# Joining each attention block with its cross-attention block, moving two products in the rounds, and refining the reciprocal roots of the normalisations

## The chip, the cores and the metric

The kernel runs on one core of a Trainium2 chip. The metric is the time of one execution on the device, in microseconds: the median of three runs. The core has five engines that work through queues of their own and wait for each other by semaphores: PE (TensorE, matrix products into PSUM, whose eight banks are called by name below), ScalarE (ACT), VectorE (DVE), GpSimd (POOL), and SP (SyncE), which here issues the transfers. A TensorE clock granted at 1.00 is 2.4 GHz, at 0.50 it is 1.2 GHz.

## What is computed

A decoder of two layers on 16 batch rows of 112 tokens with 256 features, and a context of 375 rows of 128 features for each batch row. Each of the six parts adds to x what it makes of the normalised x:

```python
def _layernorm(x, axis=-1, eps=1e-05):
    m = jnp.mean(x, axis=axis, keepdims=True)
    v = jnp.var(x, axis=axis, keepdims=True)
    return (x - m) / jnp.sqrt(v + eps)
...
    x = x + _L0_attn_ref(_layernorm(x, axis=-1), ...)
    x = x + _L0_xattn_ref(_layernorm(x, axis=-1), ctx_512, ctx_512, ...)
    x = x + _L0_ffn_ref(_layernorm(x, axis=-1), ...)
    x = x + _L1_attn_ref(_layernorm(x, axis=-1), ...)
    x = x + _L1_xattn_ref(_layernorm(x, axis=-1), ctx_512, ...)
    x = x + _L1_ffn_ref(_layernorm(x, axis=-1), ...)
```

Layer 0's first part is a causal attention of 16 heads on lines (Pluecker coordinates of pairs of points); layer 1's is a linear attention of 8 heads with rotary positions, a convolution of the values over 5 tokens and a gate. The second part of both layers is a cross attention of 16 heads of 16 features: softmax(q k / 4) v over the 375 context rows, then an output product. The third part is a mixture of 8 experts of width 1024, of which a token takes two in layer 0 and one in layer 1; its router takes 8 logits a token from the normalised x. All of it is in float32.

## The kernel before, in words

The program is a row of blocks: line attention (L225), cross attention (L577), route (L1504), experts (L1704), then linear attention (L1099), cross attention, route and experts again. Each block owns its tiles, PSUM banks and semaphores, and ends with a barrier of all engines (`Phase.close`, L79 to L82). A "row" or block b below is one batch row: 112 tokens on the partitions. Every engine's order is written out by hand as a loop over steps t, in which a call is guarded by the batch row that it serves.

**Line attention.** PE projects a row to points and values, turns the lines, makes the scores, the values product (L284, 16 matmuls over all heads), the turn of the result (L350), the turn of the normalised result (L326) and the output product (L332). GpSimd takes the reciprocal length of each line by a power (L571, 112x32, once per row), and every four rows the reciprocal root of the variance (L542 ff.).

**Cross attention.** A batch row has eight rounds (slots 0 to 7), each for two heads, and `round_of` (L713) does two things that belong to different rows:
- scores of a pair that comes five rounds or more ahead (`ahead`, L639): query rows x keys, 112 x 375 in each of the two banks bsc (L704). VectorE takes their maximum over the keys (L975) into mx. The next pair's scores go into the same banks and wait for that maximum (in the fill they alternate with bp);
- shifted scores of the current pair (L710): keys x queries, three blocks of 125 keys, into the two banks bp. ScalarE takes their exponential (L892) into p. The maximum comes in through the product: row j of the turned queries qT holds minus the maximum, against a row of ones in the keys.

Between the rounds stand PE's other products. `values` (L753, 12 matmuls) multiplies the exponentials of two rounds with the context values and gathers them in bank bo. `queries` (L792), `x_turn` (L761), `context_values` (L804, three a row) and `shift_turn` (L810, the turn of the maxima) use bank bx; `keys` (L785, two halves a row), the second of the context values, `row_turn` and `logits` (the router's) use bank bk; `u_turn` (L816), `out_turn` and `out_product` use bm. A product into a bank waits for the copy that empties it: the keys' first half, for example, waits for the logits' copy by VectorE:

```python
            def keys(b, m):
                if m == 0:
                    reused(pe, k_copied, 2 * b)
                    reused(pe, lg_set, b - 4)
```

The keys and queries that PE makes have their heads beside each other; SP spreads them by transfers to 32 partitions a head (`spread_k`, `spread_q`, L645 ff.), and `spread_nm` (L671) writes the turned maxima into qT. A row's first shifted score waits for these four transfers of the maxima. VectorE also adds the output product to x (`finish`, L1007), takes its statistics, and normalises the row again for the router (`second_norm`, L1017), behind GpSimd's reciprocal root (L1090 an addition, L1092 a power). `row_logits` (L1034) adds the router's bias.

The loop over t begins at -3: the fill. Then rounds without shifted scores run: eleven rounds of scores alone, two pairs of banks in turn, with identity products (L697) between them that nothing reads; five or nine more stand behind the queries of row 0. Before the loop, `row_scales` (L167) takes the reciprocal roots of all 16 rows. In the last ten rounds there are no scores left that lie ahead, and the shifted products alone go through bp.

**Route and experts.** VectorE and GpSimd sort the tokens by expert, PE counts and locates them by products (L1504 ff.). Then PE works through tiles of 128 tokens: a turn (L1791), the first product with W1 (L1803), the second with W2 (L1814). Rows and weights come by gathering transfers of GpSimd.

**Linear attention.** GpSimd takes each row's reciprocal root as soon as its statistics are there (`row_scale`, L1452), PE makes queries, keys and values, and the loop over the rows ends with three steps in which only rests of the last rows are left.

## Time and the profile before

| what | value |
|---|---|
| median of three runs | 1477.61 us (1465.64 to 1478.43) |
| the profiled execution | 1464.74 us |
| its span | 1463.0 us |
| mean granted TensorE clock | 0.921 |
| PE busy | 1291.2 us (88%) |
| PE weight loads (beside PE) | 1030.9 us (70%) |
| VectorE busy | 701.8 us (48%) |
| ScalarE busy | 558.0 us (38%) |
| GpSimd busy | 444.7 us (30%) |

The profile is one execution. Its span goes from the first to the last instruction that counts; 1.74 us lie around it. A busy share is a mean over stages with different limits, so the stages are read apart. The cross attention of layer 0 begins at 152.7 us and its rounds with shifted scores at 182.6; route begins at 483.4, the experts at 512.5, the linear attention at 777.6, the second cross attention at 932.8, its rounds with shifted scores at 963.9, and the second route at 1254.8. In rows of the timeline the columns are the start in us, the duration, the engine, the operation and what it reads and writes; what follows is the wait ahead of it and what ended that wait.

### The profile page before, as it was taken

Reading aid. Unit: us, or ns where it says so; the run is one execution under the profiler, and the core shown is the slowest. Engines: PE = TensorE matmul, PEld = TensorE weight load, DVE = VectorE, ACT = ScalarE, POOL = GpSimd, SP = SyncE. Lnnn points to the kernel's source line nnn. Section 1 sums busy time; section 2 is a strip of 40 time slices with the busy share of each in tenths; the row PEclk is TensorE's granted clock in tenths of the full one; section 3 lists DMA queues with packets and bytes.
Section 4 is the critical chain, followed back from the end, with each engine's and each line's share of the span. In section 5 each row is a group of like instructions: output and inputs, shape, how many; then the busy total and the mean of one; then the engine's idle time right before and its main releaser. Section 6 shows DMA issues by size and latency. Waiting matters only on the chain. (4 is left out here: it accounts for less than half of the span.)

```text
span 1463.0 us, 34595 instructions
## 1 busy us (share of the span) xinstructions
PE 1291.2 (88%) x13568; PEld 1030.9 (70%) x13568; DVE 701.8 (48%) x1744; ACT 558.0 (38%) x1246; POOL 444.7 (30%) x654
## 2 busy tenths in 40 slices
PE   5998899999998299999994999789999998559996
PEld 2666467777776199999993777567777776459996
DVE  4785445655551612222222999545555552322222
ACT  2777145555553022222221555135555553112221
POOL 5985300000000246666543221200000000135662
PEclk9999799999996589999997999799999997579998
DMA  7000111111110379999973000011111110279994
GB/s 242 2 2 2 24 30 37 40 36 37 41 32 7 133 270 336 344 344 345 329 293 105 1 1 1 15 32 40 45 43 43 42 43 23 79 207 344 362 362 149
DMA packets 61355, 177.89 MB, mean 122 GB/s; under 512 B 20608, under 2 KB 41953, under 8 KB 46756
## 3 DMA queue, kind: packets, MB, share of 16 engines
q0 software_dynamic: 22176, 141.55, 27.0%
q1 hardware_dynamic: 39044, 34.46, 9.2%
q8 instruction: 95, 1.56, 0.4%
q14 instruction: 40, 0.33, 0.1%
HBM read 147.62 MB, written 12.85 MB: 110 GB/s over the span
## 5 line engine op out<-in xcount | busy, mean ns | idle before, releaser
L975 DVE TENSOR_REDUCE xa_mx<-xa_ps_s 112x2 f32<-112x750 f32 x246 | 231.5, 941 | 214.6 <-PE xa_ps_s L704 211.3
L892 ACT ACTIVATE xa_p<-xa_ps_p 125x672 f32<-125x672 f32 x256 | 187.2, 731 | 243.7 <-PE xa_ps_p L710 243.7
L710 PEld LDWEIGHTS xa_ps_p<-xa_qT,xa_kT 32*125 32x125 f32 x3072 | 201.8, 193 | 98.5 <-ACT xa_p L892 66.4
L710 PE MATMUL xa_ps_p<-xa_qT,xa_kT 32*125 32x112 f32 x3072 | 246.3, 293 | 27.0 <-DVE xa_mx L975 10.4
L704 PE MATMUL xa_ps_s<-xa_kT,xa_qT 32*112 32x375 f32 x984 | 221.2, 526 | 0.8 <-DMA xa_qT<-xa_qU 0.8
L1803 PEld LDWEIGHTS ex_ps_h<-ex_xT,ew_w 128*128 128x128 f32 x1792 | 212.9, 195 | 4.8 <-issue 2.0
L1803 PE MATMUL ex_ps_h<-ex_xT,ew_w 128*128 128x128 f32 x1792 | 213.4, 278 | 1.3 <-ACT ex_xT L1833 1.3
L1814 PE MATMUL ex_ps_y<-ew_w,ex_hT 128*128 128x256 f32 x896 | 202.7, 379 | 0.0
L1814 PEld LDWEIGHTS ex_ps_y<-ew_w,ex_hT 128*128 128x128 f32 x896 | 165.9, 190 | 20.2
L1837 ACT ACTIVATE ex_hT<-ex_ps_h,ew_w 128x128 f32<-128x128 f32 x224 | 70.1, 364 | 281.6 <-PE ex_ps_h L1803 281.6
L1849 DVE TENSOR_SCALAR ex_hT<-ex_ps_h,ew_w 128x128 f32<-128x128 f32 x224 | 68.2, 346 | 161.7 <-PE ex_ps_h L1803 161.7
L1090 POOL TENSOR_SCALAR rstd<-mv 112x1 f32<-112x1 f32 x32 | 7.1, 221 | 421.8 <-DVE mv L1015 421.8
L753 PE MATMUL xa_ps_o<-xa_p,xa_v 125*17 125x112 f32 x3072 | 104.5, 272 | 0.0
L571 POOL TENSOR_TENSOR line_inv<-line_ss,nhalf 112x32 f32<-112x32 f32 x16 | 87.6, 5477 | 9.4 <-DVE line_ss L476 9.3
L753 PEld LDWEIGHTS xa_ps_o<-xa_p,xa_v 125*17 125x17 f32 x3072 | 69.5, 100 | 15.0 <-issue 1.6
L785 PE MATMUL xa_ps_k<-cT,wk_x 128*128 128x375 f32 x128 | 59.0, 544 | 15.2 <-DVE lg L1038 10.9
L704 PEld LDWEIGHTS xa_ps_s<-xa_kT,xa_qT 32*112 32x112 f32 x984 | 67.9, 171 | 3.6 <-issue 1.7
L1868 DVE TENSOR_TENSOR ex_y<-ex_ps_y,ew_w 128x256 f32<-128x256 f32 x35 | 14.9, 424 | 109.5 <-PE ex_ps_y L1814 86.5
L1095 POOL TENSOR_TENSOR x<-x,crow 112x256 f32<-112x256 f32 x16 | 11.6, 726 | 178.4 <-DVE xa_xn L178 178.4
L1740 POOL DMA_INDIRECT ex_xg<-xn,ex_now x56 | 55.7, 994 | 23.1 <-issue 21.3
L903 ACT ACTIVATE xa_kU<-xa_ps_k,bk_x 128x375 f32<-128x375 f32 x64 | 36.7, 574 | 42.3 <-PE xa_ps_k L785 42.2
L1833 ACT ACTIVATE ex_xT<-ex_ps_t 128x256 f32<-128x256 f32 x56 | 21.5, 384 | 79.2 <-PE ex_ps_t L1791 79.2
(304 smaller groups left out, 1981.6 us busy)
## 6 DMA issues: line engine op xcount, KB each, us to landing
xa_kT<-xa_kU SPq DMA_DIRECT2D x128, 93.8 KB, 2.2
xa_qT<-xa_qU SPq DMA_DIRECT2D x64, 56.0 KB
xn<-xa_x SPq DMA_DIRECT2D x32, 112.0 KB, 2.1
lin_yg<-ys SPq DMA_DIRECT2D x16, 224.0 KB, 5.1
cT<-in_ctxT SPq DMA_DIRECT2D x4, 750.0 KB, 8.2
xa_qT<-xa_nmT SPq DMA_DIRECT2D x128, 1.8 KB
x<-in_x SPq DMA_DIRECT2D x4, 448.0 KB, 6.1
xn<-x SPq DMA_DIRECT2D x16, 112.0 KB, 2.1
```

Source lines behind the costliest of these rows:

```text
L571: pool.tensor_tensor(inv[:, b % 2], ss[:, b % 2], g.nhalf[:, :], ALU.pow).then_inc(inv_done, 1)
L704: return pe.matmul(score_banks(b, pair)[0:S, i, 0:CL], qT[r:r + 32, b % RB, n, :], kT[r:r + 32, b % RB, n, :], start=True, stop=True)
L710: return pe.matmul(bp[0:CT, i, c * S:(c + 1) * S], kT[r:r + 32, b % RB, n, c * CT:(c + 1) * CT], qT[r:r + 32, b % RB, n, :], start=True, s ...
L753: last = pe.matmul(bo[32 * j:32 * j + HD + 1, n * S:(n + 1) * S], vb[:, b % VB, c, 4 * n + j, :], p[slot % 4][:, j % 2, c * S:(c + 1) * S] ...
L785: pe.matmul(bk[:, 0:CL], g.wk_x[:, layer, m * P:(m + 1) * P], g.cT[:, b, :], start=True, stop=True).then_inc(k_made, 1)
L892: act.activation(p[slot % 4][:, :, :], bp[0:CT, :, 0:NC3 * S], ACT.Exp).then_inc(exped, 1)
L975: dve.tensor_reduce(mx[:, b % 2, j:j + 2, n], score_banks(b, pair)[0:S, :, 0:CL], AX, ALU.max).then_inc(maxed, 1)
L1740: pool.indirect_dma_start(xg[:, slot, :], None, xn_dram, bass.IndirectOffsetOnAxis(ap=now[:, slot, 0:1], axis=0)) \
L1803: last = pe.matmul(bh[k][:, (j % 2) * SLOTS:(j % 2 + 1) * SLOTS], w[:, u, (1 - c) * FF + j * P:(1 - c) * FF + (j + 1) * P], xT[:, 1 - c, : ...
L1814: last = pe.matmul(by[u % 2][:, 0:D], hT[:, u % 2, j, :], w[:, u, 2 * FF + FJ + j * D:2 * FF + FJ + (j + 1) * D], start=(j == 0), stop=(j ...
L1837: last = act.activation(hT[:, u % 2, 2 * k + i, :], bh[k][:, i * SLOTS:(i + 1) * SLOTS], ACT.Relu, bias=bias(u, 2 * k + i))
L1849: last = dve.tensor_scalar(hT[:, u % 2, 2 * k + i, :], bh[k][:, i * SLOTS:(i + 1) * SLOTS], bias(u, 2 * k + i), 0.0, ALU.add, ALU.max)
```

## The change

A class `Cross` takes the place of `cross_attention`. It holds the cross block's tiles, semaphores and steps, and two functions, `line_and_cross` and `linear_and_cross`, issue an attention block's steps and the cross block's within one program block, without the barrier between them. All eight banks are one PSUM tensor there, and the cross block takes over the attention block's banks one by one, each behind a wait for its last reader. In detail:

1. The fill's work (turns, queries, keys, bias rows, the rows' scales and first scores) stands in the last two or three steps of the line and of the linear loop, and the last rows of those loops stand between the first scores. The identity products of the fill are gone. The cross block's reciprocal roots are taken in groups of four rows, the first of them within the attention loop.
2. The logits go to bank bm instead of bk. The keys' first half then waits for the copy of the turned row (x2_t) and not for the logits' copy; `finish` waits for the logits of the row before.
3. The keys' second half moves from behind the sixth round to behind the fourth; the third context product from behind the fifth to behind the sixth; the second one from behind the fourth to behind the fifth, with other banks. SP issues the second half's transfers ahead of those of the maxima.
4. In the last ten rounds the shifted products alternate between the banks bsc and bp, and the last values product moves ahead of the output product before the last.
5. `reciprocal_root` forms each reciprocal root of the normalisations in six steps of GpSimd instead of two: after the power r of the variance v it multiplies r by 1.5 - 0.5 v r r.
6. Seven identity products stand behind the locating products of route, nine ahead of the experts' products.
7. The first memsets of the cross block run at the start of the attention block; GpSimd's tables stand behind the line loop.

```diff
+def reciprocal_root(pool, g, rows, s_rstd, n):
...
+    pool.tensor_tensor(r, var, g.nhalf[:, 0:n4], ALU.pow).then_inc(s_rstd, 1)
+    pool.wait_ge(s_rstd, ROOT * n + 2)
+    pool.tensor_tensor(t, r, var, ALU.mult).then_inc(s_rstd, 1)
+    pool.wait_ge(s_rstd, ROOT * n + 3)
+    pool.tensor_tensor(t, t, r, ALU.mult).then_inc(s_rstd, 1)
+    pool.wait_ge(s_rstd, ROOT * n + 4)
+    pool.tensor_scalar(t, t, -0.5, 1.5, ALU.mult, ALU.add).then_inc(s_rstd, 1)
+    pool.wait_ge(s_rstd, ROOT * n + 5)
+    pool.tensor_tensor(r, r, t, ALU.mult).then_inc(s_rstd, 1)
...
+                if t == NB - 1:
+                    values(t, 3)
+                if on(t - 1):
+                    out_product(t - 1)
...
+    def shifted_banks(self, b, pair):
+
+        r = self.PAIRS * b + pair
+        return self.bsc if r >= self.LAST and (r - self.LAST) % 2 == 0 else self.bp
...
+                r = PAIRS * t + slot
+                if r == c.LAST:
+                    pe.wait_ge(c.maxed, PAIRS * NB)
+                    reused(pe, c.exped, r - 1)
+                else:
+                    reused(pe, c.exped, r if r < c.LAST else r - 1)
...
+                last = pe.matmul(bm[0:S, D:D + NE], c.x2T[:, n, :], g.wr[:, layer, n, :], start=(n == 0), stop=(n == 1))
...
+                reused(pe, c.k_copied, 2 * b)
+                reused(pe, c.x2_t, b - 4)
...
+                round_of(t, 3)
+                if on(t + 1):
+                    context_values(t + 1, 0)
+                if on(t + 2):
+                    keys(t + 2, 1)
+                round_of(t, 4)
...
+                round_of(t, 5)
+                if on(t + 1):
+                    context_values(t + 1, 2)
+                    shift_turn(t + 1)
...
+            u_turn(NB - 2)
+            values(NB - 1)
+            cs.context_values(0, 0)
+            pe.wait_ge(rooted, 2 * NB)
+            cs.first_round(0, 0)
+            ao_turn(NB - 2)
+            cs.first_round(0, 1)
+            out_product(NB - 2)
...
+                if b in (10, 14):
+                    pool.wait_ge(x_stats, 2 * (b - 6))
+                    cs.group_scale((b - 10) // 4)
...
+            pe.wait_ge(x_t, NB)
+            cs.x_turn(0)
+            inverse_spread(NB - 2)
+            keys_values(NB - 1)
+            q_turn(NB - 1)
+            cs.queries(0)
...
+            out_product(NB - 2)
+            cs.keys(0, 0)
+            numerators(NB - 1)
+            cs.keys(0, 1)
...
+                if t == NB:
+                    cs.q_copy(0)
+                    cs.bias_copies()
...
+            for _ in range(7):
+                pe.matmul(br[:, 0:P], g.ident[:, :], g.ident[:, :], start=True, stop=True)
...
+            for _ in range(9):
+                pe.matmul(bh[0][:, 0:P], g.ident[:, :], g.ident[:, :], start=True, stop=True)
```

PE where the line block ends and the cross block begins, before. L326 is the turn of the normalised result, L332 the output product, L350 the turn of the result; L785 and the lines behind it are the cross block's keys, row turn, queries, bias rows, identity products (L699) and first scores (L704):

```order
L350 MATMUL line_ps_b<-ident,line_uT 112x128 x4
L326 MATMUL line_ps_b<-ident,line_ao 128x112 x2
L332 MATMUL line_ps_b<-wo_l,line_aoT 112x256 x2
L272 UNCONDITIONAL_BRANCH
L695 UNCONDITIONAL_BRANCH
L785 MATMUL xa_ps_k<-cT,wk_x 128x375
L761 MATMUL xa_ps_x<-ident,xa_xn 128x112 x2
L792 MATMUL xa_ps_x<-xa_xT,wq_x 128x112 x4
L834 MATMUL xa_ps_m<-wo_x,bvb 112x256 x2
L835 MATMUL xa_ps_m<-rows,ones 112x256
L836 MATMUL xa_ps_m<-br,ones 112x8
L699 MATMUL xa_ps_p<-ident 128x128 x5
```

After the change, PE from the scores of the line block's last row on. L893 is the line block's values product, L925 its scores, L939 its output product, L957 and L933 its turns; L474 are keys, L481 queries, L493 a context product and L377 first scores of the cross block:

```order
L925 MATMUL line_ps_all<-line_lqT,line_lkT 112x112 x16
L481 MATMUL line_ps_all<-xa_xT,wq_x 128x112 x4
L474 MATMUL line_ps_all<-cT,wk_x 128x375
L939 MATMUL line_ps_all<-wo_l,line_aoT 112x256 x2
L957 MATMUL line_ps_all<-ident,line_uT 112x128 x4
L893 MATMUL line_ps_all<-line_e,line_v 17x112 x16
L493 MATMUL line_ps_all<-wv_x,cT 125x256
L377 MATMUL line_ps_all<-xa_kT,xa_qT 112x375 x2
L933 MATMUL line_ps_all<-ident,line_ao 128x112 x2
L377 MATMUL line_ps_all<-xa_kT,xa_qT 112x375 x2
L939 MATMUL line_ps_all<-wo_l,line_aoT 112x256 x2
```

The last output products, which stood ahead of two branches, now stand behind and between the cross block's first scores, and keys and queries ahead of the line block's last scores and values.

PE from behind the fourth round of a batch row to the end of the sixth and what follows it, before. L710 are shifted scores, L704 scores, L753 values, L804 context products, L785 keys and L810 the turn of the maxima:

```order
L804 MATMUL xa_ps_x<-wv_x,cT 125x256
L804 MATMUL xa_ps_k<-wv_x,cT 125x256
L710 MATMUL xa_ps_p<-xa_qT,xa_kT 125x112 x2
L704 MATMUL xa_ps_s<-xa_kT,xa_qT 112x375 x2
L710 MATMUL xa_ps_p<-xa_qT,xa_kT 125x112 x4
L753 MATMUL xa_ps_o<-xa_p,xa_v 17x112 x12
L804 MATMUL xa_ps_x<-wv_x,cT 125x256
L710 MATMUL xa_ps_p<-xa_qT,xa_kT 125x112 x2
L704 MATMUL xa_ps_s<-xa_kT,xa_qT 112x375 x2
L710 MATMUL xa_ps_p<-xa_qT,xa_kT 125x112 x4
L785 MATMUL xa_ps_k<-cT,wk_x 128x375
L810 MATMUL xa_ps_x<-ident,xa_nm 16x112
```

The same place after the change, with shifted scores at L383, scores at L377, values at L434, context products at L493, keys at L474 and the turn of the maxima at L499:

```order
L493 MATMUL line_ps_all<-wv_x,cT 125x256
L474 MATMUL line_ps_all<-cT,wk_x 128x375
L383 MATMUL line_ps_all<-xa_qT,xa_kT 125x112 x2
L377 MATMUL line_ps_all<-xa_kT,xa_qT 112x375 x2
L383 MATMUL line_ps_all<-xa_qT,xa_kT 125x112 x4
L434 MATMUL line_ps_all<-xa_p,xa_v 17x112 x12
L493 MATMUL line_ps_all<-wv_x,cT 125x256
L383 MATMUL line_ps_all<-xa_qT,xa_kT 125x112 x2
L377 MATMUL line_ps_all<-xa_kT,xa_qT 112x375 x2
L383 MATMUL line_ps_all<-xa_qT,xa_kT 125x112 x4
L493 MATMUL line_ps_all<-wv_x,cT 125x256
L499 MATMUL line_ps_all<-ident,xa_nm 16x112
```

The keys went up by two rounds, into the place of the second context product, and the two later context products went down by one round each.

SP's transfers for one step of the loop, before (keys at L653, zeros and queries at L662 and L664, the turned maxima at L671, the stored row at L676):

```order
L653 DMA xa_kT<-xa_kU 64x375 x2
L662 DMA xa_qT<-xa_zeros 4x448
L664 DMA xa_qT<-xa_qU 64x2x112 x2
L671 DMA xa_qT<-xa_nmT 1x4x112 x4
L653 DMA xa_kT<-xa_kU 64x375 x2
L676 DMA xn<-xa_x 112x256
```

And after the change (keys at L324, zeros and queries at L331 and L333, maxima at L340, the stored row at L345):

```order
L324 DMA xa_kT<-xa_kU 64x375 x2
L331 DMA xa_qT<-xa_zeros 4x448
L333 DMA xa_qT<-xa_qU 64x2x112 x2
L324 DMA xa_kT<-xa_kU 64x375 x2
L340 DMA xa_qT<-xa_nmT 1x4x112 x4
L345 DMA xn<-xa_x 112x256
```

The second transfer of the keys went ahead of the four transfers of the maxima.

## Rows read from the trace of the kernel before

**Rows 1.** Stages: us, PE, PEld, DVE, ACT, POOL busy, PEclk, DMA, GB/s

```profile
152.70:182.60 29.90, 26.47 (x124) 14.70 (x124) 15.65 (x25) 4.75 (x12) 12.44 (x24) 0.84 0.13 29
...
182.60:442.10 259.50, 244.54 (x3768) 183.70 (x3768) 149.06 (x251) 135.33 (x255) 19.77 (x39) 0.99 0.15 36
442.10:469.20 27.10, 23.84 (x276) 18.96 (x276) 2.11 (x7) 10.41 (x18) 0.79 (x2) 0.67 0.04 10
...
918.30:932.80 14.50, 7.82 (x30) 5.55 (x30) 8.92 (x32) 2.45 (x8) 0.00 (x0) 0.63 0.00 0
...
1225.20:1254.80 29.60, 27.11 (x262) 21.46 (x261) 2.11 (x7) 9.29 (x15) 0.77 (x2) 0.51 0.06 17
```

**Rows 2.** Waits of PE in layer 0's rounds: total us, times, longest

```profile
PE xa_ps_k L785 <- DVE lg L1038: 5.5, 11, 0.5
...
PE xa_ps_p L710 <- issue: 1.7, 2, 0.9
```

**Rows 3.** Timeline around rounds one to three; last two of layer 1

```profile
379.80 0.73 ACT L892 ACTIVATE xa_p<-xa_ps_p 125x672 f32<-125x672 f32 x1 [1.37 <-PE xa_ps_p L710]
...
380.87 0.87 PE L785 MATMUL xa_ps_k<-cT,wk_x 128*128 128x375 f32 x2 [0.50 <-DVE lg L1038]
...
382.70 0.73 ACT L892 ACTIVATE xa_p<-xa_ps_p 125x672 f32<-125x672 f32 x1 [0.35 <-PE xa_ps_p L710]
...
384.74 0.73 ACT L892 ACTIVATE xa_p<-xa_ps_p 125x672 f32<-125x672 f32 x1 [1.30 <-PE xa_ps_p L710]
...
983.68 0.73 ACT L892 ACTIVATE xa_p<-xa_ps_p 125x672 f32<-125x672 f32 x1 [1.10 <-PE xa_ps_p L710]
...
986.05 0.73 ACT L892 ACTIVATE xa_p<-xa_ps_p 125x672 f32<-125x672 f32 x1 [0.36 <-PE xa_ps_p L710]
```

**Rows 4.** Timeline from the line block to the first shifted score

```profile
142.04 0.96 PE L284 MATMUL line_ps_b<-line_e,line_v 112*17 112x112 f32 x32 [1.25 <-ACT line_e L415]
...
163.63 0.94 DVE L975 TENSOR_REDUCE xa_mx<-xa_ps_s 112x2 f32<-112x750 f32 x1 [1.64 <-PE xa_ps_s L704]
...
170.23 1.04 PE L792 MATMUL xa_ps_x<-xa_xT,wq_x 128*128 128x112 f32 x8
...
176.45 0.17 DVE L997 TENSOR_SCALAR xa_nm<-xa_mx 112x16 f32<-112x16 f32 x1
...
182.59 0.55 PE L710 MATMUL xa_ps_p<-xa_qT,xa_kT 32*125 32x112 f32 x2 [1.68 <-DMA xa_qT<-xa_nmT]
```

**Rows 5.** Timeline from the linear block to the first shifted score

```profile
917.59 0.68 PE L1219 MATMUL lin_ps_nd<-lin_qT,lin_kv 128*128 128x112 f32 x4
...
943.97 0.89 PE L704 MATMUL xa_ps_s<-xa_kT,xa_qT 32*112 32x375 f32 x4 [0.84 <-DMA xa_qT<-xa_qU]
...
945.11 0.80 PE L785 MATMUL xa_ps_k<-cT,wk_x 128*128 128x375 f32 x2
...
963.86 0.55 PE L710 MATMUL xa_ps_p<-xa_qT,xa_kT 32*125 32x112 f32 x2 [1.68 <-DMA xa_qT<-xa_nmT]
```

**Rows 6.** Timeline of the last ten rounds, two shifted products

```profile
442.12 0.91 PE L710 MATMUL xa_ps_p<-xa_qT,xa_kT 32*125 32x112 f32 x12
...
451.60 1.60 PE L710 MATMUL xa_ps_p<-xa_qT,xa_kT 32*125 32x112 f32 x12 [0.83 <-ACT xa_p L892]
```

**Rows 7.** Timeline of GpSimd and what waits for it, three places

```profile
112.63 5.50 POOL L571 TENSOR_TENSOR line_inv<-line_ss,nhalf 112x32 f32<-112x32 f32 x1 [0.90 <-DVE line_ss L476]
...
480.68 0.41 DVE L178 TENSOR_SCALAR xa_x<-x,mv,rstd 112x256 f32<-112x256 f32 x1 [1.00 <-POOL rstd L1092]
...
788.33 0.19 POOL L1458 TENSOR_TENSOR lin_shift<-mv,rstd 112x1 f32<-112x1 f32 x1
...
788.61 0.24 POOL L1460 TENSOR_SCALAR lin_shift<-lin_shift 112x1 f32<-112x1 f32 x1
```

**Rows 8.** First expert tile in the timeline; a later one in the chain

```profile
513.89 6.45 PE L1803 MATMUL ex_ps_h<-ex_xT,ew_w 128*128 128x128 f32 x32 [0.65 <-ACT ex_xT L1833]
...
1314.15 3.57 PE ex_ps_h L1803 x32
```

1224 lines of the change are left out of this document (714 added, 510 removed).

## The prediction, made before the changed kernel was run

> **What bounds the kernel now.** I read the stages first: busy time, granted clock and DMA share from one boundary to the next [rows 1]. The reader is to see that PE is busy for 244.54 of the 259.50 us of layer 0's rounds at a clock of 0.99, and that the stretches around them are poor: 29.90 us before the rounds (a barrier, then eleven rounds of first scores alone) and 27.10 and 29.60 us for the last ten rounds, at 0.67 and 0.51. So there are three places to look at: the rounds, what comes before them, what comes behind them. Next I read the waits of PE within the rounds [rows 2], then a piece of the timeline around one such wait [rows 3], then the timeline from the end of the line block to the first shifted score [rows 4], the same for the linear block [rows 5], the last ten rounds [rows 6], GpSimd's short operations on the row scales [rows 7], and the first expert tile beside a later one [rows 8].
>
> In the rounds the step is set by a loop and not by one engine's work: scores on PE, their maximum on VectorE (0.94 us, [rows 4]), then the next scores into the same bank. A plain round takes 2.04 us (the exponentials at 382.70 and 384.74, [rows 3]). PE's other work goes into that loop's gap, and costs only where it is longer than the gap, or waits.
>
> **The sum, part by part**, against the profiled execution: 1464.74 us, of which the span is 1463.0. The median of the three runs is 1477.61, 12.9 above it; one of the three, 1465.64, stands at it.
>
> *Line block joined to the cross block, layer 0.* Today the last values product of the line block starts at 142.04 and the first shifted score at 182.59 [rows 4]: 40.5 us with a barrier and a fill between. Behind the change PE does the fill's opening work inside the line block's last two steps: four halves of the keys at 0.80 [rows 5], two queries at 1.04 [rows 4], and two row turns and the bias rows, which I set at 2 from the queries' eight records in 1.04. That is 3.2 + 2.1 + 2 = 7.3 us. Much of it would lie in PE's waits for the exponentials (1.25 us before the product at 142.04), but each piece also stands in front of the scores that the next exponentials need, so I charge all of it. The values product then ends at 142.04 + 0.96 + 7.3 = 150.3, and with a context product (0.5) and a pair of first scores (0.89, [rows 5]) the first maximum starts at 151.7, where it now starts at 163.63. From there to the row shifts it is 12.8 us today (163.63 to 176.45), and from the shifts to the first shifted score 6.1 (176.45 to 182.59, which ends on the shifts' transfers). The 12.8 hold eight maxima, 7.5; the other 5.3 are waits and small copies, in whose place the line block's last two rows come. I let these take between 3.9 and the 5.3. The turn of the shifts no longer queues behind a keys half, so the 6.1 may become 5.1. Taken as they are the two stretches give 170.6, at their short ends 168.2; I take 169.4. **−13.2** (−17 if the inserted work hides, −4 if PE runs the fill at half clock).
>
> *Linear block joined, layer 1.* PE ends the last full step at 918.27, the first scores come at 943.97 and the first shifted score at 963.86 [rows 5]. Ahead of the first scores the joined order has the linear block's own rest (PE busy for 7.82 us at a clock of 0.63 behind 918.30, [rows 1], so 4.9 at the upper clock), 6 us of keys, queries and turns, and 2.4 us of waits that I allow, as VectorE takes the queries' copy and the bias copies before it divides. So the scores start at 931.6, the maximum at 932.5, the shifts 11.8 and the first shifted score another 5.6 us later: 949.9. **−14.0** (−18 to −6).
>
> *Logits in another bank.* The keys' first half now waits for the logits' copy, because both use one bank: 5.5 us in eleven waits in layer 0 [rows 2], the same row stands for layer 1's rounds, and the step from 379.80 to 382.70 is 2.90 [rows 3]. What is late when the wait goes? Layer 1's early blocks, which have no logits yet, show it: 983.68 to 986.05, 2.37, set by values and keys on PE [rows 3]. So 0.53 × 11 = 5.8 per layer. The finish gets a new wait for the logits of the row before, which were made a block earlier: nothing.
>
> *Keys' second half behind round four.* It leaves the place behind the sixth round, and meets a context product there. The round is then between a plain one, 2.04, and one with values and keys, 2.37; a context product is one matmul where values are twelve, so I take 2.18: +0.14 in 14 blocks, 2.0 per layer. In return the second half's transfer no longer queues behind the four shift transfers on SP; PE's two waits of 1.7 us in all in layer 0 [rows 2] go. Together **−5.5** in layer 0 and **−3.8** in layer 1 (−13 to +2 for both; the loss if the copies of three context products, now in two banks, hold up the turn of the shifts).
>
> *Last ten rounds.* Today each shifted product waits for the exponential before it, as there is one bank pair; the freed score banks now alternate with it. At 2.4 GHz such a product takes 0.91, at 1.2 GHz 1.60 with a wait of 0.83 for ScalarE [rows 6]. With PE never waiting, its work is what remains: busy times scaled by the granted clock, 23.84 × 0.67 = 16.0 and 27.11 × 0.51 = 13.8 [rows 1], so about 15 us at 2.4 GHz and 27 at 1.2. PE then runs nearly without a gap, as in the rounds, so I take two thirds of the way to the upper clock: 19.5. 27.1 − 19.5 and 29.6 − 19.5: **−7.6 and −10.1** (−27 to −2 for both).
>
> *Newton step.* Four more short operations in a chain. Two neighbours of that kind start 0.28 apart [rows 7], so 1.1 us a chain. In the rounds the normalised row is wanted three rounds later: hidden. In the line block GpSimd is the nearest engine to the bound, and has 0.90 us free ahead of its long root of 5.50 in each step [rows 7]; three steps get the chain, two a whole new one of some 2.5 us for the cross block's first rows. The first three fit but for 0.2; of the other two I take it that VectorE, which needs the long root a step later, absorbs the rest: nothing, at most 3. Behind the last row it is bare, VectorE waits 1.00 us for the root there [rows 7]: +1.1 a layer, and 0.4 a layer since the last output product but one now waits behind the last values: **+3.0** (0 to +5). At the start of the linear block two chains stand ahead of the first queries and keys: **+2.2** (1.1 to 3.3).
>
> *Identity products ahead of the experts.* PE waits for the gathered rows anyway, so sixteen products a layer cost nothing; without that cover they would cost some 4 us (0.13 for a record of the queries, [rows 4], twice that at half clock). The first tile's products take 6.45 us at half clock against 3.57 later [rows 8]; I give back 1 us of it per layer: **−2** (−5.8 to +4).
>
> Sum: −13.2 − 14.0 − 5.5 − 3.8 − 7.6 − 10.1 + 3.0 + 2.2 − 2.0 = −51.0, 1413.7 for an execution like the profiled one. As two of three runs lie 12.9 higher and no view says why, I add a third of that: **1418**.
>
> **A rule weighed against the rows.** The fill loses its identity products, which kept PE occupied between the scores. In the rounds, where PE also changes banks at each step, the clock stayed at 0.99; in the last ten rounds, with waits of 0.83, it fell to 0.51 [rows 1, 6]. The Trainium skill, page "TensorE: Matmul & The Clock Gate", section "A second HAM failure mode: psum-queue depth-cycling", says that a kernel which cycles through PSUM banks can leave PE idle so often between groups that its clock swings between the two levels. By that rule the new fills and last rounds would run at 1.2 GHz, the first rival's 1443; the trace agrees with it in the last rounds and not in the rounds themselves.
>
> **Rivals.**
> - *Half clock around the rounds.* The last ten rounds stay at 27 us (a gain of 2.7 and not 17.7), and each fill loses 5 us of its join: 1413.7 + 25 + 4 = 1443. For it: rows 1's 0.51. Against: PE's waits there are what the change removes.
> - *The joins are tighter than drawn.* VectorE or ScalarE, in order, holds the line block's last rows behind the cross block's copies; both joins end at the weak side, +17: 1435. For it: ScalarE has a keys' copy right ahead of the last exponentials. Against: the fill's VectorE work is under 12 us either way.
> - *Better.* Both joins and both ends at the good side, −22: 1396.
> - *Slower.* One mechanism: PE enters the rounds at 1.2 GHz after the fill and does not rise, since every round then leaves PE in step with slow neighbours. A plain round then takes about 2.9 (the 1.10 beside the maximum grows by 1.60 / 0.91, the maximum stays) for 2.04, 7 us a block of eight. From 51 / 7 = 7.3 blocks of 32 on the gain is gone; at ten it is 1489. Against: today's rounds are entered at half clock too (the mean of the first stretch is 0.84, [rows 1]) and the mean over all of them is still 0.99.
> - *The join does nothing.* The first shifted score stays tied to the shifts' transfers and a late row scale, and the rest comes to nothing: 1460.
>
> **How the numbers follow.** Forecast 0.48, tighter joins 0.15, half clock 0.15, better 0.15, no effect 0.04, slower 0.03. The forecast's own range is 1403 to 1432. To leave out no more than 2 in 10 it reaches to the better case and past 1443: 1390 to 1450. A measurement of this kernel tells about 1% from no change, 14.8 us. Below 1463 lie the first four cases: 0.92 faster, 0.05 within 1%, 0.03 slower.
>
> **What would show it.** First shifted scores near 169 and, counted from the linear block's start, some 14 us earlier; no wait of keys for the logits, and a step of 2.37 from round one to two; 2.18 behind round four; last ten rounds near 20 us with a clock above 0.8; the first queries and keys of the linear block 2.2 us later. The prediction is wrong if the clock stays at half in the rounds or in both fills, if the last ten rounds still take 27 us, or if the shifts' transfers start no earlier than today.

## The result and the profile after

| | before | after |
|---|---|---|
| median of ten runs | 1472.15 us | 1410.01 us (1400.90 to 1425.15) |
| the profiled execution | 1464.74 us | 1405.83 us |
| its span | 1463.0 us | 1404.1 us |
| mean granted TensorE clock | 0.921 | 0.949 |

The ratio is 0.9575, with a 95% interval of 0.9537 to 0.9612. One of the ten runs after the change, 1425.15 us, was in a slower state with a lower granted clock, and the ratio leaves it out. The forecast was 1418 within 1390 to 1450; the sum behind it, 1413.7 for an execution like the profiled one, stands 7.9 above the 1405.83 measured. The terms did not all hit: some were too large and others too small, so the stages come first. They are the windows of [rows 1] in the changed kernel: the first scores of layer 0, its rounds, its last ten rounds, what lies behind them, and layer 1's last ten rounds (columns as there).

```profile
152.20:174.00 21.80, 18.16 (x69) 7.71 (x69) 13.13 (x21) 2.91 (x8) 4.16 (x9) 0.73 0.00 1
174.00:428.40 254.40, 244.25 (x3779) 184.06 (x3780) 149.04 (x251) 134.29 (x256) 29.71 (x91) 0.99 0.15 36
428.40:444.90 16.50, 14.14 (x263) 11.21 (x262) 2.14 (x7) 9.79 (x18) 1.56 (x6) 1.00 0.06 16
444.90:460.00 15.10, 7.62 (x54) 5.76 (x54) 3.95 (x13) 1.62 (x4) 3.11 (x12) 0.70 0.05 15
1179.70:1196.20 16.50, 14.19 (x263) 11.25 (x263) 2.11 (x7) 9.84 (x18) 1.55 (x6) 1.00 0.11 31
```

The rounds take 254.40 us for 259.50. The last ten take 16.50 for 27.10 and 29.60, and now at a clock of 1.00, where they had 0.67 and 0.51. (These windows do not all begin at the same event of the loop; from exponential to exponential, in the table of stages below, the last ten take 15.8 us for 25.4 and 29.8.) The first scores still stand out, with a clock of 0.73. The one row of PE's waits within layer 0's rounds (total, times, longest) says that the waits for the logits' copy and for the keys' second half [rows 2] are gone. The wait for the maxima is what is left, and it has grown from 3.2 us to 8.0:

```profile
PE line_ps_all L383 <- DVE xa_mx L679: 8.0, 17, 1.1
```

The next lines are the join of layer 0 in the timeline; L893 is the line block's values product, L377 first scores, L679 a maximum, L383 shifted scores. It answers to [rows 4]:

```profile
142.10 0.96 PE L893 MATMUL line_ps_all<-line_e,line_v 112*17 112x112 f32 x32
...
146.52 0.57 ACT L600 ACTIVATE xa_kU<-line_ps_all,bk_x 128x375 f32<-128x375 f32 x1 [2.60 <-PE line_ps_all L474]
146.99 1.72 ACT L1062 ACTIVATE line_e<-line_ps_all 112x896 f32<-112x896 f32 x2
...
150.44 1.69 PE L893 MATMUL line_ps_all<-line_e,line_v 112*17 112x112 f32 x32 [1.86 <-ACT line_e L1066]
...
153.21 1.60 PE L377 MATMUL line_ps_all<-xa_kT,xa_qT 32*112 32x375 f32 x4
...
154.85 0.94 DVE L679 TENSOR_REDUCE xa_mx<-line_ps_all 112x2 f32<-112x750 f32 x1 [5.52 <-PE line_ps_all L377]
...
174.04 0.55 PE L383 MATMUL line_ps_all<-xa_qT,xa_kT 32*125 32x112 f32 x2 [1.81 <-DMA xa_qT<-xa_nmT]
```

The last values product starts at 150.44 for 142.04, takes 1.69 for 0.96, and a pair of first scores takes 1.60 for 0.89: this stretch runs at 1.2 GHz. The first shifted score stands at 174.04 for 182.59, 8.6 us earlier and not 13.2. ScalarE's exponential (L1062) stands behind a copy of the keys (L600) that waited 2.60 us for PE.

The join of layer 1, which answers to [rows 5]: the first scores, the first maximum, the first shifted score.

```profile
910.05 0.89 PE L377 MATMUL lin_ps_all<-xa_kT,xa_qT 32*112 32x375 f32 x4
...
911.55 0.88 DVE L679 TENSOR_REDUCE xa_mx<-lin_ps_all 112x2 f32<-112x750 f32 x1
...
926.05 0.55 PE L383 MATMUL lin_ps_all<-xa_qT,xa_kT 32*125 32x112 f32 x2 [1.78 <-DMA xa_qT<-xa_nmT]
```

From the first scores to the first shifted score it takes 16.00 us, where it took 19.89.

The end of layer 0, from the last exponential (L589) to the last logits (L750); L518 are output products, L186 the two last normalised rows:

```profile
444.12 0.73 ACT L589 ACTIVATE xa_p<-line_ps_all 125x672 f32<-125x672 f32 x1 [0.43 <-PE line_ps_all L383]
...
445.60 1.12 PE L518 MATMUL line_ps_all<-wo_x,xa_aoT 128*112 128x256 f32 x4
...
450.36 0.41 DVE L186 TENSOR_SCALAR xa_x<-x,mv,rstd 112x256 f32<-112x256 f32 x1 [1.29 <-POOL rstd L181]
...
451.25 1.92 PE L518 MATMUL line_ps_all<-wo_x,xa_aoT 128*112 128x256 f32 x4
...
457.08 0.41 DVE L186 TENSOR_SCALAR xa_x<-x,mv,rstd 112x256 f32<-112x256 f32 x1 [2.09 <-POOL rstd L181]
...
459.58 0.17 DVE L750 TENSOR_TENSOR lg<-line_ps_all,xa_brb 112x8 f32<-112x8 f32 x1 [2.09 <-PE line_ps_all L461]
```

There are two waits for GpSimd's row scale, of 1.29 and 2.09 us, where one of 1.00 stood [rows 7], and the second output product starts only behind the first of them.

The next table has the stages of all profiled runs, as differences of starts in each run's timeline. "To first" is the first exponential of layer 0. "Rounds" runs from there to the 118th exponential, "ten" from that to the last, "end" from that to the last logits; "linear" runs from the turn of the last expert tile to layer 1's first exponential; "experts" are route and experts, each layer's:

```
run                to first  rounds   ten   end  experts  linear  rounds   ten   end  experts    span
before                184.3   258.7  25.4  14.8    276.2   206.2   258.6  29.8  14.7    194.3  1463.0
after                 175.8   252.5  15.8  15.5    275.6   192.6   251.9  15.8  15.4    193.3  1404.1
e1 copy behind        168.6   252.6  15.8  15.5    275.6   195.6   252.1  15.8  15.4    193.3  1400.2
e2 one bank           181.7   252.1  25.4  17.2    274.4   191.7   252.1  25.3  16.8    193.6  1430.4
e3 one bank, busy     175.4   252.6  23.5  15.5    274.6   189.7   251.6  23.5  15.4    193.3  1415.1
e4 rounds only        182.8   255.1  15.5  10.9    276.3   206.3   251.9  15.5  11.1    195.0  1420.3
e5 logits back        171.0   256.6  15.8  15.4    275.6   195.1   259.1  15.8  15.4    193.5  1413.1
e6 keys late          177.1   252.8  15.4  15.3    275.8   192.7   251.9  15.4  15.4    193.6  1405.4
e7 no Newton step     173.5   252.1  15.8  12.9    274.5   188.9   251.9  15.8  12.8    193.0  1391.3
e8 no identity        175.4   252.4  15.8  15.4    276.1   192.0   251.9  15.8  15.4    196.1  1406.3
e9 again              176.7   252.5  15.8  15.5    275.6   192.6   251.9  15.8  15.4    193.4  1405.2
e10 values back       176.9   252.6  15.8  12.5    275.5   191.8   252.1  15.8  12.4    193.6  1399.0
e11 join busy         171.9   250.5  15.8  15.5    274.6   190.2   250.3  15.8  15.4    193.5  1393.4
e12 together          169.0   251.6  15.8  11.1    275.6   189.6   251.6  15.8  10.5    193.8  1384.4
```

Columns that no edit of a run touches repeat within 2 us, but for "to first", which spans 171.0 to 181.7 where it is not edited, and "linear", which spans 189.7 to 195.6. "Linear" goes with the clock: PE runs at 1.2 GHz for a while ahead of layer 1's first scores, for 13.7 us in e1 and e5 (195.6 and 195.1), 6.8 in the changed kernel, e6, e8 and e9 (192.0 to 192.7), 3.4 in e2 and e10 (191.7 and 191.8) and not at all in e3, e7, e11 and e12 (188.9 to 190.2).

### The profile page after: what moved, and what is told of

The parts are those of the page before. It is cut to its first block and busy times, and to the rows that moved or that the text cites. A ratio compares the mean times of both kernels' runs of the same rounds, so it can differ in the third digit from the quotient of the medians.

```text
span 1404.1 us, 34771 instructions
## 1 busy us (share of the span) xinstructions
PE 1254.0 (89%) x13560; PEld 1006.7 (72%) x13560; DVE 702.8 (50%) x1743; ACT 553.7 (39%) x1244; POOL 491.0 (35%) x892
## 5 line engine op out<-in xcount | busy, mean ns | idle before, releaser
L679 DVE TENSOR_REDUCE xa_mx<-line_ps_all 112x2 f32<-112x750 f32 x128 | 120.3, 940 | 105.0 <-PE line_ps_all L377 103.2
L679 DVE TENSOR_REDUCE xa_mx<-lin_ps_all 112x2 f32<-112x750 f32 x128 | 120.3, 940 | 96.7 <-PE lin_ps_all L377 94.7
L171 POOL TENSOR_SCALAR var<-mv 112x1 f32<-112x1 f32 (+1 forms) x60 | 14.8, 247 | 430.0 <-DVE mv L726 357.3
L589 ACT ACTIVATE xa_p<-line_ps_all 125x672 f32<-125x672 f32 x128 | 93.3, 731 | 110.7 <-PE line_ps_all L383 110.7
L589 ACT ACTIVATE xa_p<-lin_ps_all 125x672 f32<-125x672 f32 x128 | 93.3, 731 | 110.0 <-PE lin_ps_all L383 110.0
L383 PEld LDWEIGHTS line_ps_all<-xa_qT,xa_kT 32*125 32x125 f32 x1536 | 94.6, 185 | 47.4 <-ACT xa_p L589 38.3
L383 PEld LDWEIGHTS lin_ps_all<-xa_qT,xa_kT 32*125 32x125 f32 x1536 | 94.5, 185 | 47.0 <-ACT xa_p L589 38.1
L383 PE MATMUL line_ps_all<-xa_qT,xa_kT 32*125 32x112 f32 x1536 | 116.0, 284 | 11.9 <-DVE xa_mx L679 9.3
L383 PE MATMUL lin_ps_all<-xa_qT,xa_kT 32*125 32x112 f32 x1536 | 115.9, 284 | 11.8 <-DVE xa_mx L679 9.3
L377 PE MATMUL line_ps_all<-xa_kT,xa_qT 32*112 32x375 f32 x512 | 116.0, 534 | 1.5 <-DVE xa_mx L679 1.5
L377 PE MATMUL lin_ps_all<-xa_kT,xa_qT 32*112 32x375 f32 x512 | 115.3, 529 | 0.4 <-DVE xa_mx L679 0.2
```

Of the source, the lines that this page charges most:

```text
L377: return pe.matmul(c.score_banks(b, pair)[0:S, i, 0:CL], c.qT[r:r + 32, b % RB, n, :], c.kT[r:r + 32, b % RB, n, :], start=True, stop=True)
L383: return pe.matmul(c.shifted_banks(b, pair)[0:CT, i, n3 * S:(n3 + 1) * S], c.kT[r:r + 32, b % RB, n, n3 * CT:(n3 + 1) * CT], c.qT[r:r + 32 ...
L589: act.activation(c.p[slot % 4][:, :, :], c.shifted_banks(t, slot)[0:CT, :, 0:NC3 * S], ACT.Exp).then_inc(c.exped, 1)
L679: dve.tensor_reduce(c.mx[:, b % 2, j:j + 2, n], c.score_banks(b, pair)[0:S, :, 0:CL], AX, ALU.max).then_inc(c.maxed, 1)
```

## The experiments

The first four, the second four and the last four runs were each timed together. The kernel before had medians of 1464.18, 1475.45 and 1466.18 us beside them, and spreads up to 44 us; the changed kernel once more, beside the last four (e9), had 1406.62 (1405.53 to 1407.30). Edits are against the changed kernel where nothing else is said.

**e2 and e3: what made the last ten rounds shorter, the banks or the clock.**

```diff
-        return self.bsc if r >= self.LAST and (r - self.LAST) % 2 == 0 else self.bp
+        return self.bp
...
+                    for _ in range(3):
+                        pe.matmul(c.bsc[:, 0, 0:P], g.ident[:, :], g.ident[:, :], start=True, stop=True)
```

The added lines are e3's alone. For e2:

> The changed kernel with the last ten rounds' shifted products in one pair of banks again. Theory (clock): with the waits for the exponentials the granted clock falls again as before the change, the last ten rounds take 23 to 28 us for 14.2 in each layer, and the time rises by 18 to 28 us. Rival (banks alone): the clock stays up now, a round costs what it cost before the change at the upper clock (1.74 to 2.19), the ten take 19, and the time rises by about 10 us.

For e3:

> The run with one pair of banks in the last ten rounds, with three identity products behind each shifted product, into banks that nothing reads, so that PE has work while it waits. Theory (clock): the granted clock stays near 1.0, the ten rounds take 18 to 20 us in each layer, and the time is 8 to 18 us under that of the run without them, 8 to 12 over the changed kernel. Rival (banks alone): waits and not the clock make the ten rounds long, and the identity products change nothing or add up to 4 us a layer.

Measured: 1429.10 us for e2 (1422.81 to 1432.08) and 1416.57 for e3. The ten rounds of both layers in e2, then in e3 (windows, columns as in [rows 1]):

```profile
433.80:459.10 25.30, 22.57 (x263) 17.64 (x263) 2.14 (x7) 9.54 (x17) 1.56 (x6) 0.66 0.04 11
1194.60:1219.90 25.30, 22.55 (x263) 17.61 (x263) 2.11 (x7) 9.57 (x17) 1.55 (x6) 0.67 0.07 20
```

```profile
428.00:451.50 23.50, 23.39 (x318) 19.28 (x319) 2.14 (x7) 9.47 (x17) 1.56 (x6) 1.00 0.04 11
```

In e2 the ten rounds take 25.4 and 25.3 us as before the change in layer 0, and the clock falls to 0.66; the time rises by 19 us: the theory. That is 9.6 and 9.5 a layer over the changed kernel, and the end is 1.7 and 1.4 longer beside it, as it begins at 1.2 GHz. In e3, where PE has work in its waits, the clock is 1.00 and the end is 15.5 again, but the ten rounds still take 23.5, against 18 to 20 expected. PE is busy for 23.39 of them: the identity products (0.94 us for three) stand also where PE had no wait. So with one pair of banks the clock falls where PE waits and holds where the same waits are filled. The clock's part of the 9.6 is 1.9 at least (25.4 less 23.5). The steps narrow it further. These are exponentials of the kernel before in layer 0, whose clock falls at 451.2; e2 has the same steps:

```profile
449.07 0.73 ACT L892 ACTIVATE xa_p<-xa_ps_p 125x672 f32<-125x672 f32 x1 [1.46 <-PE xa_ps_p L710]
450.81 0.73 ACT L892 ACTIVATE xa_p<-xa_ps_p 125x672 f32<-125x672 f32 x1 [0.48 <-PE xa_ps_p L710]
453.24 0.73 ACT L892 ACTIVATE xa_p<-xa_ps_p 125x672 f32<-125x672 f32 x1 [1.70 <-PE xa_ps_p L710]
```

With one pair of banks a step takes 1.74 us at 2.4 GHz and 2.43 behind the fall. The first four steps of e2's ten, ahead of the fall, take 1.73, 2.08, 2.19 and 1.74. If the other six ran as these did, the ten would take about 19 us, an estimate, and then some 6 of the 9.6 are the clock's and the rest the banks'.

**e4: the kernel before, with the rounds' edits alone.** The logits go to bm and the last ten rounds use both pairs of banks.

```diff
-                    reused(pe, lg_set, b - 4)
+                    reused(pe, x2_t, b - 4)
...
+        return bsc if r >= LAST and (r - LAST) % 2 == 0 else bp
```

> The kernel before with two parts of the change alone: the logits in the output product's bank, and the two pairs of banks in turn in the last ten rounds; blocks are not joined, the keys' second half stays where it was, no Newton step, no added identity products. Theory: the parts add up, the step from a row's first to its second exponential falls from 2.90 to 2.37 (about 6 us a layer), the last ten rounds from 23.6 and 28.1 to some 14 to 15, so the time falls by 30 to 36 us against the kernel before, and what the joins bring with the rest is 22 to 28. Rival: the last ten rounds keep their clock only behind the joined block, they gain 5 a layer, and the time falls by 20 to 24.

Measured: 1432.48 us (1421.98 to 1440.70), which is 31.7 under the kernel before beside it, as the theory has it, and 22.5 over the changed kernel's 1410.01; ratio 0.9849 (0.9760 to 0.9939). The profiled execution is the shortest of the four, with a span of 1420.3. The rounds are 3.6 and 6.7 us shorter, the ten rounds 9.9 and 14.3, and the joined block is not needed for it. What the expectation did not have is the end, 10.9 and 11.1 us for 14.8 and 14.7:

```profile
453.21 1.12 PE L842 MATMUL xa_ps_m<-wo_x,xa_aoT 128*112 128x256 f32 x4
...
453.33 0.73 ACT L906 ACTIVATE xa_p<-xa_ps_p 125x672 f32<-125x672 f32 x1 [0.43 <-PE xa_ps_p L715]
...
464.27 0.17 DVE L1053 TENSOR_TENSOR lg<-xa_ps_m,xa_brb 112x8 f32<-112x8 f32 x1 [1.87 <-PE xa_ps_m L788]
```

The order there is that of the kernel before, and the clock differs: it falls at 463.1 us, where it fell at 451.2 before, ahead of the whole end. The output product of the row before the last starts at 453.21, 0.12 us ahead of the last exponential; in the changed kernel it starts 1.48 us behind it (445.60 and 444.12).

**e10: the last values product behind that output product.**

```diff
-                if t == NB - 1:
-                    values(t, 3)
                 if on(t - 1):
                     out_product(t - 1)
                 if on(t - 2):
                     logits(t - 2)
+                if t == NB - 1:
+                    values(t, 3)
```

> The changed kernel with the last values product behind the output product before the last again, as before the change. Theory: that place costs 1.6 to 2 us a layer, since the row before the last is finished that much later and the last row's output product stands behind its turn, so from the last exponential to the last logits it takes 13.2 to 13.9 us in place of 15.46, and the time falls by 3 to 4 us. Rival (as predicted): 0.4 a layer, less than 1 us in all.

Measured: 1402.06 us (1395.83 to 1407.29) beside e9's 1406.62, and the end at 12.5 and 12.4 for 15.5 and 15.4. That is 2.9 us a layer, more than the theory and seven times what was predicted. In layer 0, 1.8 of it lies ahead of the last row's output product, which is the theory's size. The other 1.2 is that product and the logits behind it, which run at 2.4 GHz in e10 and at 1.2 GHz in the changed kernel (the product takes 1.03 us for 1.92).

**e7: no Newton step.**

```diff
-    pool.wait_ge(s_rstd, ROOT * n + 2)
-    pool.tensor_tensor(t, r, var, ALU.mult).then_inc(s_rstd, 1)
...
-    pool.tensor_tensor(r, r, t, ALU.mult).then_inc(s_rstd, 1)
```

> The changed kernel without the four Newton operations behind each power: the reciprocal root is the power alone. Theory: they cost 1.2 us where GpSimd is the nearest to the bound of the line block, up to 2 us at that block's end, 2.2 us at the start of the linear block and 1 to 2 us behind the last row of each layer, so the time falls by 5 to 9 us. Rival (hidden): only the chain behind the last rows is bare, and the time falls by 2 us at most.

Measured: 1393.80 us (1392.97 to 1401.90), span 1391.3. The end is 2.5 and 2.6 us shorter (12.9 and 12.8): two chains of 1.1 us and more stand one behind the other there, not one. "Linear" is 3.7 shorter; of these 2.2 lie between the block's first statistics and its first queries and keys (5.58 us for 7.76), as predicted, and 1.6 between these and the first exponential, since the clock's fall ahead of layer 1's first scores is not there. In the line block the changed kernel's long roots of GpSimd lag by 1.15 us or more from the second row on; this is the second one, which began at 29.56 before and begins at 29.74 in e7:

```profile
29.88 0.20 POOL L181 TENSOR_TENSOR rstd<-rstd,root 112x4 f32<-112x4 f32 x1
...
30.71 5.50 POOL L1269 TENSOR_TENSOR line_inv<-line_ss,nhalf 112x32 f32<-112x32 f32 x1
```

So 5.1 + 2.2 + 1.2 = 8.5 us of the step's cost can be named, within the 5 to 9 expected; the time fell by more than that, and the rest of the 12.8 between the spans lies in stages that spread as much without an edit.

**e5 and e6: the two moves within the rounds, undone.** In e5 the logits go back to bk, in e6 the keys' second half goes back behind the sixth round, with the context products and SP's order as before.

```diff
-                reused(pe, c.x2_t, b - 4)
+                reused(pe, c.lg_set, b - 4)
```

```diff
                     context_values(t + 1, 0)
-                if on(t + 2):
-                    keys(t + 2, 1)
+                    context_values(t + 1, 1)
                 round_of(t, 4)
...
-                    context_values(t + 1, 2)
+                if on(t + 2):
+                    keys(t + 2, 1)
+                if on(t + 1):
                     shift_turn(t + 1)
```

> The changed kernel with the logits in the keys' bank again, so that the keys' first half waits for VectorE's copy of the logits. Theory: the step from a row's first to its second exponential goes back from 2.37 to 2.90 in twelve or thirteen rows of each layer, a row from 17.24 to 17.77, and the time rises by 12 to 14 us. Rival: the other wait that the change put in (the finish waits for the logits) and the bank hold the step anyway, and the time changes by less than 3 us.

> The changed kernel with the keys' second half behind the sixth round again, the context products where they stood before, and SP's transfers of the maxima ahead of those of the keys' second half. Theory (nothing in it): the fifth step falls back from 2.09 to 2.03, 0.9 us a layer, and PE's two waits of 1.7 us in all for the keys come back in layer 0, so the time is the same within 3 us. Rival (as predicted): the move costs 0.14 in 14 rows of each layer and its undoing wins 1 to 4 us. Rival (banks): the old order collides with the logits' new bank and loses over 5 us.

Measured: e5 1416.16 us (1414.81 to 1421.51), e6 1411.71 (1407.12 to 1415.31). In e5 the wait of [rows 2] is back, now put down to nothing that the view sees (total, times, longest):

```profile
PE line_ps_all L471 <- issue: 5.0, 11, 0.5
```

A row takes 17.73 us for 17.23, and the step from the first to the second exponential 2.86 for 2.37, in eleven rows of each layer: 5.5 a layer. (The columns have 4.1 and 7.2 more; PE fell to half clock within row 14 of layer 0 in the changed kernel, of layer 1 in e5. That stretch costs 1.5: row 14 takes 11.8 us up to the last ten rounds where it is there and 10.3 where it is not.) The theory stands with eleven rows and not twelve or thirteen; the time is 6 to 10 us over the changed kernel's (1410.01 and 1406.62), less than the 12 to 14 expected. In e6 the step from the fourth to the fifth exponential is 2.03 for 2.09, and three rows of layer 0 and one of layer 1 take 0.8 to 1.0 us more. The rounds take 252.8 and 251.9 for 252.5 and 251.9, but e6 has no stretch at half clock in row 14 of layer 0: over the fourteen rows ahead of it, it takes 242.5 us for 240.7. So the move gains 1.8 us in layer 0, nothing in layer 1, and too little for the times.

**e8: no identity products ahead of the experts.**

```diff
-            for _ in range(9):
-                pe.matmul(bh[0][:, 0:P], g.ident[:, :], g.ident[:, :], start=True, stop=True)
```

The seven of route go in the same way.

> The changed kernel without the seven identity products behind the locating products and the nine ahead of the experts. Theory: each layer's experts take 1.3 us longer again, as the first tile begins at half clock, and route 0.3 us less, so the time rises by 2 us, too little for the times and visible in the stages only. Rival: the products stand in the way of the gathered rows' first turn, and the time falls by 1 to 3 us.

Measured: 1411.92 us (1407.95 to 1419.03). "Experts" are 0.5 and 2.8 longer, 3.3 in all for the 2 expected. Layer 1's first tile in the changed kernel, and in e8:

```profile
1240.20 3.81 PE L2101 MATMUL ex_ps_h<-ex_xT,ew_w 128*128 128x128 f32 x32 [0.65 <-ACT ex_xT L2131]
```

```profile
1239.49 6.64 PE L2096 MATMUL ex_ps_h<-ex_xT,ew_w 128*128 128x128 f32 x32 [0.65 <-ACT ex_xT L2126]
```

With the products ahead it takes 3.81 us in place of 6.64; in layer 0 the first tile still takes 5.44, for 5.86 in e8.

**e1, e9 and e11: why the join of layer 0 gave 8.6 us and not 13.2.** In e1 ScalarE copies the keys' second halves behind the line block's last exponentials. In e11 identity products fill two waits of PE.

```diff
                 if on(t - 3):
                     exps(t - 3)
+                if NB + 1 <= t < NB + 3:
+                    cs.k_copy(t - NB - 1, 1)
...
-                if NB <= t < NB + 2:
-                    cs.k_copy(t - NB, 1)
```

```diff
             u_turn(NB - 2)
+            pe.wait_ge(cx.q_copied, 2)
+            for _ in range(8):
+                pe.matmul(cx.bx[:, 0:P], g.ident[:, :], g.ident[:, :], start=True, stop=True)
             values(NB - 1)
...
+            for _ in range(6):
+                pe.matmul(bm[:, 0:P], g.ident[:, :], g.ident[:, :], start=True, stop=True)
             for t in range(NB + 2):
                 round_of(t, 0)
```

> The changed kernel, with ScalarE's copy of the second half of the keys put behind the exponentials of the line block's last two rows instead of ahead of them. Theory (copies): these copies hold up the last exponentials by 1.3 and 2.2 us and leave PE idle 1.86 us ahead of the last values product, so the first exponential of layer 0's rounds comes 3 to 5 us earlier than at 175.8, and the time falls by 3 to 5 us against the changed kernel (1405.8 in its profile to about 1402). Rival (clock): PE falls to 1.2 GHz behind the line block whatever ScalarE does, the first scores still take 1.6 us a pair, and 1.5 us at most are won. Rival (transfers): the first shifted score stays tied to the maxima's transfers, nothing is won.

> The changed kernel once more, unedited, as the measure for the three runs beside it. Both theories of layer 0's join expect the line block's last values product to end near 152 and the first exponential between 171 and 182: if the granted clock decides (theory), it is near 171 where PE keeps 2.4 GHz through the first scores and 175 or later where it falls to 1.2 ahead of them; if it does not (rival), it is 175 to 176 whatever the clock.

> The changed kernel with eight identity products ahead of the line block's last values product, where PE waits 1.86 us for the exponentials, and six ahead of the rounds in each layer, where it waits 1.8 us for the maxima's transfers; nothing reads them. Theory (waits lower the clock): the stretch at 1.2 GHz behind the line block goes, layer 0's first exponential comes near 171 in place of 175.8, the first rows of each layer take 17.0 in place of 17.1 to 18.3, and the time falls by 3 to 8 us. Rival (the clock falls in any case): the first exponential stays at 175 or later and the time is the same or up to 2 us longer.

Measured: e1 1402.22 us (1399.12 to 1403.32), e9 1406.62, e11 1395.06 (1394.79 to 1400.28). The same products in e1:

```profile
147.99 0.96 PE L893 MATMUL line_ps_all<-line_e,line_v 112*17 112x112 f32 x32
...
149.50 0.89 PE L377 MATMUL line_ps_all<-xa_kT,xa_qT 32*112 32x375 f32 x4
...
166.87 0.55 PE L383 MATMUL line_ps_all<-xa_qT,xa_kT 32*125 32x112 f32 x2 [1.91 <-DMA xa_qT<-xa_nmT]
```

And the lines of e11, where L1012 and L532 are the identity products:

```profile
148.51 1.95 PE L1012 MATMUL line_ps_all<-ident 128*128 128x128 f32 x16
150.54 0.96 PE L895 MATMUL line_ps_all<-line_e,line_v 112*17 112x112 f32 x32
...
152.06 0.89 PE L377 MATMUL line_ps_all<-xa_kT,xa_qT 32*112 32x375 f32 x4
...
168.34 2.59 PE L532 MATMUL line_ps_all<-ident 128*128 128x128 f32 x12
170.86 0.36 PE L383 MATMUL line_ps_all<-xa_qT,xa_kT 32*125 32x112 f32 x2
```

And in e5, whose join has the changed kernel's order unedited:

```profile
149.96 0.96 PE L888 MATMUL line_ps_all<-line_e,line_v 112*17 112x112 f32 x32 [1.87 <-ACT line_e L1061]
...
151.47 0.89 PE L377 MATMUL line_ps_all<-xa_kT,xa_qT 32*112 32x375 f32 x4
```

e9 repeats the profiled execution: the clock falls at 151.4, the first exponential comes at 176.7. In e11 the wait of 1.86 us is filled, the scores take 0.89, and the first shifted score stands at 170.86, behind the second group of identity products, which ends only then. The rounds are 2.0 and 1.6 us shorter: 0.6 and 1.6 because each layer's first row begins at 2.4 GHz (16.46 us for 17.08 and 18.04), and in layer 0 another 1.5 because the stretch at half clock in row 14 is not there. The time falls by 11.6 us against e9, more than expected: 4.8 to the first exponential, 3.6 in the rounds, 2.4 in "linear" and 1.0 in layer 0's experts. The edit answers for some 6 of these, 4.0 from the last values product to the first exponential and 2.2 in the first rows; the rest lies where nothing was edited.

e5 had the same order and the same wait (1.87 us), and PE kept 2.4 GHz up to 162.9: its first exponential is at 171.0. In the eight other profiled runs with that order the first scores ran at 1.2 GHz, in part at least, and the first exponential came between 173.5 and 181.7. From the start of the last values product to the first exponential it takes 25.4 us in the changed kernel and in e9 and 21.0 in e5. So the clock is the difference, 4.4 us; in the run whose wait is filled it held, but what spared e5 is not settled.

In e1 the last values product starts 2.4 us earlier (147.99) and the first exponential 7.2. Of these 0.3 were there ahead of the edit (the values product two rows earlier starts at 134.10 for 134.40), 2.1 come from the copies, less than the 3 to 5 of the theory, and 4.7 from the clock, as in e5, since it held up to 163.8; no wait is left ahead of that product. The span is only 3.9 shorter, as "linear" is 3.0 longer, where nothing was edited.

**e12: the cheaper edits together**, e1's, e10's and e7's, and with them the last row's output product ahead of the turn of the row before it.

```diff
+                if t == NB:
+                    out_product(t - 1)
                 if on(t - 2):
                     row_turn(t - 2)
...
-            if b == NB - 1:
+            if b >= NB - 2:
                 pe.wait_ge(c.x_summed, NB)
```

> The changed kernel with four edits: ScalarE's copies of the keys' second half behind the line block's last exponentials, the last values product behind the output product before the last, the last row's output product ahead of the turn and the logits of the row before it, and no Newton operations, so the reciprocal root is the power alone. Theory (the costs found so far add up): 4 us from the join, 4 from the values product, 2 to 3 from the order at the end, 10 from the Newton step, so 1384 to 1391 us where the changed kernel has 1404 to 1410. Rival (they overlap): behind the last row one chain hides the other, and 1390 to 1396 is left.

Measured: 1385.83 us (1384.17 to 1387.28), ratio to before 0.9444 (0.9402 to 0.9485), within the theory's range. It is 20.8 under e9. The end is 11.1 and 10.5; 15.5 less 2.9 and 2.6 is 10.0 already, so the new order at the end brought nothing that the others had not, and 1.1 and 0.5 of their sum are missing, as the rival had it, or are what the order costs. e11's filled waits, the largest gain of an edit that keeps the Newton step, were not put together with it.

## Why the prediction was right, and where its steps were not

| term | predicted | measured |
|---|---|---|
| join, layer 0 | -13.2 (-17 to -4) | -8.5 |
| join, layer 1, with the linear block's start | -14.0 + 2.2 = -11.8 | -13.6 |
| rounds | -5.5 and -3.8 | -6.2 and -6.7 |
| last ten rounds | -7.6 and -10.1 | -9.6 and -14.0 |
| Newton step and order at the end | +3.0 | +1.4 |
| route and experts | -2.0 | -1.6 |
| sum | -51.0 | -58.8 (the spans: -58.9) |

The forecast was nearer than its terms. Their misses add up to 18 us, and to 7.8 only because some of them have the other sign; that is luck. The 4.3 us added to the sum for the kernel before, whose median lay above its profile, came out as 4.2 (1410.01 and 1405.83), with no reason known for either.

- **Join, layer 0.** The whole came out at the upper clock: 169.4 was predicted for the first shifted score, and 169.21 is measured in e5, where the clock held, and 170.86 where PE's wait is filled. Its parts did not: the work put in was charged at 7.3 us and moved the last values product by about 5, and the copies' 2.1 and the line block's 1.2 from the Newton step, which the sum did not have, came on top. What failed is the assumption that PE's inserted work keeps the clock. It fell to 1.2 GHz at 150.4 behind a wait of 1.86 us, which was 4.4 us. That wait has the cause that the second rival named, ScalarE's copy of the keys right ahead of the last exponentials (2.1 us, e1). Two rivals so came true in one place, each for a part.
- **Join, layer 1.** About -16 without the linear block's start, for -14.0. The first scores came where they were drawn, 12.2 us earlier for 12.4 counted from the first queries and keys; from the first maximum to the first shifted score it takes 14.5 us (911.55 to 926.05), where it took 19.0 and 17.4 was drawn. VectorE has no gap there: eight maxima of 0.94 and 2.0 us for the last rows fill the 9.5 to the row shifts.
- **Rounds.** The 2.37 for the second step came out to the digit, and e5 shows the wait as its cause. The keys' move was set at 0.14 a row and costs 0.06, and PE's waits that were to go are gone (e6 has three of them, of 0.8 to 1.0 us a row, in layer 0). In layer 1 the kernel before also ran 3.4 us at half clock from 1215.7 on, within row 14, and the changed one did so in layer 0; at 1.5 us each, the gains without these stretches are 7.7 and 5.2 for the 5.5 and 3.8 predicted.
- **Last ten rounds.** The mechanism was right and the size off: "two thirds of the way" to the upper clock (from 27 to 15 us that is 19.0, and the sum took 19.5) was all the way. PE's work at the upper clock was worked out as 16.0 and 13.8 us, and the profile after has 14.14 and 14.2 in 16.5. e2 shows that one pair of banks brings the clock's fall back. The first rival, 27 us and half clock, did not come.
- **The end.** +1.4 looks near +3.0 and is the sum of three larger terms. The Newton step costs 2.5 a layer and not 1.1, since the last row's output product stands behind the turn of the row before, so two chains are in series. The moved values product costs 2.9 and not 0.4. The two overlap: taken together, from e4's end to the changed kernel's, they are 4.5 and 4.3. Against it the end, which ran wholly at 1.2 GHz before, starts at the upper clock: 10.9 and 11.1 in e4 for 14.8 and 14.7, a gain of 3.8 and 3.6 that the prediction did not have at all.
- **Newton step elsewhere.** The linear block's start was right (2.2). "Nothing" in the line block was 1.2.
- **Identity products.** Of the right order: e8 gives 3.3 of "experts" for the 2.0 predicted, but 0.5 and 2.8 and not 1 a layer; layer 0's first tile kept most of its length. The price named for uncovered products was read too low: one product is two records (x16 for eight of them in e11), so sixteen at half clock are some 8 us and not 4, by the prediction's own 0.13 a record.
- **The better rival.** Its 22 us do not add up: the good sides of both joins and of the last ten rounds give 3.8 + 4.0 + 9.3 = 17.1, so 1401 and not 1396.
- **The rule weighed.** The Trainium skill, page "TensorE: Matmul & The Clock Gate", section "A second HAM failure mode: psum-queue depth-cycling", lays clock swings to kernels that cycle through PSUM banks and leave PE idle between groups. Here the run that alternates between two pairs of banks held 1.00, and the one with a single pair fell to 0.66: what counts here is the idleness in that rule and not the cycling, and the second pair of banks took the idleness away.

## What to carry to other kernels

Before costing a stretch at the upper clock, look for PE's last wait ahead of it: 1.86 us in one place went before 4.4 us of loss behind it, and a few products that nothing reads held the clock there. Count what stands in series at a drain (which turn, which scale, which product in one queue), since a chain that is hidden in the steady state is paid there once for each row. And when parts of a change act on the same clock, undo them one at a time: the +0.7 us a layer at the end were 2.5 and 2.9, undone one at a time, against 3.7.
